# Attention output turned by 32x32 block transposes on VectorE, value bias folded into the output bias

## The diff under test

The copies to `au`, the eight `au` transposes and the four `at` transposes of each batch on TensorE, and the biased copies to `aT` on ScalarE are gone. VectorE transposes each 128x512 half of the weighted values from PSUM in blocks of 32x32 (`tq`), takes the reciprocals, divides, and transposes the 128x512 result back in blocks of 32x32 (`aT`). The channels of `aT` then stand in another order, and the output weights are loaded a second time in that order with eight DMAs. The value bias goes through the output weights once at the start and is added to the output bias. The `1/XS` fill of `vx` carries the factor that ScalarE applied.

```diff
-            pool.memset(vx[...], 1.0)
+            pool.memset(vx[...], 1.0 / XS)
...
+            by_quadrant = wo_t.rearrange("(k l i d) n -> l i d k n", l=2, i=4, d=HD)
+            for l in range(2):
+                for i in range(4):
+                    row = VW * i + HD * l
+                    sp.dma_start(wop32[row:row + HD, :, :], by_quadrant[l, i]).then_inc(s["wop_in"], 16)
...
 (ScalarE)
-                def sums(half):
-                    if c.real:
-                        wait(act, s["pv_done"], GROUPS * c.n + 2 * (half + 1))
-                        wait(act, s["tn_done"], TT * c.n)
-                        act.activation(au[:, 2 * half:2 * half + 2, :].rearrange("p g s -> p (g s)"), bank[:, 4, :],
-                                       ACT.Copy).then_inc(s["au_ready"], 1)
...
-                    wait(act, s["ta_done"], o.n + 1)
-                    wait(act, s["al_ready"], o.n)
-                    for k in range(KD):
-                        act.activation(aT[:, k, :], misc[1][:, k, :], ACT.Identity, scale=XS,
-                                       bias=bias_s[:, 4 + k:5 + k]).then_inc(s["aT_ready"], 1)
-                    wait(act, s["aT_ready"], 2 * (o.n + 1))
+                    wait(act, s["aT_ready"], o.n + 1)
...
 (VectorE: after gated_piece 7, and after route_logits)
+                def turned(half):
+                    if c.real:
+                        wait(dve, s["pv_done"], GROUPS * c.n + 2 * (half + 1))
+                        if half == 0:
+                            wait(dve, s["at_ready"], KD * c.n)
+                        dve.transpose(tq[:, 2 * half:2 * half + 2, :, :].rearrange("p g q c -> p (g q c)"), bank[:, 4, :]).then_inc(s["tq_ready"], 1)
...
 (VectorE: after maxima 2)
-                    wait(dve, s["ta_done"], o.n)
-                    for t in range(TT):
-                        ...
-                        dve.reciprocal(rec[:, t, :], heads[:, :, HD]).then_inc(s["rec_ready"], 1)
-                    for t in range(TT):
-                        ...
-                        dve.tensor_tensor(at[:, t, :]..., heads[:, :, 0:HD],
-                                          rec[:, t, :].unsqueeze(2).to_broadcast([P, H, HD]), ALU.mult).then_inc(s["at_ready"], 1)
+                    wait(dve, s["tq_ready"], 2 * (o.n + 1))
+                    dve.reciprocal(rec[:, :, :], tq[:, :, :, HD]).then_inc(s["rec_ready"], 1)
+                    wait(dve, s["rec_ready"], o.n + 1)
+                    wait(dve, s["aT_ready"], o.n)
+                    for half in range(KD):
+                        groups = slice(2 * half, 2 * half + 2)
+                        dve.tensor_tensor(at[:, half, :, :].rearrange("p q (l d) -> p l q d", l=2), tq[:, groups, :, 0:HD],
+                                          rec[:, groups, :].unsqueeze(3).to_broadcast([P, 2, QB, HD]), ALU.mult).then_inc(s["at_ready"], 1)
+                    wait(dve, s["at_ready"], KD * (o.n + 1))
+                    wait(dve, s["ah_ready"], o.n)
+                    wait(dve, s["al_ready"], o.n)
+                    dve.transpose(aT[:, :, :].rearrange("p k s -> p (k s)"), at[:, :, :, :].rearrange("p k q c -> p (k q c)")).then_inc(s["aT_ready"], 1)
...
 (TensorE)
+            def value_bias_out():
+                ...
+                for k in range(KD):
+                    mm = pe.matmul(bank[:, 7, 0:D], bvb[:, k, :], wo32[:, k, :], start=(k == 0), stop=(k == KD - 1))
+                mm.then_inc(s["bov_done"], 1)
...
-                        wait(pe, s["au_ready"], 2 * c.n + group // 2)
+                        wait(pe, s["tq_ready"], 2 * c.n + group // 2)
...
                 scores(c, 2)
-                attention_by_token(0)
                 scores(c, 3)
-                attention_by_token(1)
                 gate_up_piece(1)
                 scores(c, 4)
                 q_or_k(0)
                 gate_up_piece(2)
                 scores(c, 5)
                 q_or_k(1)
-                attention_transposed()
                 gate_up_piece(3)
```

More of the change, by code:

```diff
@@ L44 @@
 VW = 32
+QB = S // VW
 STACK = 3 * HD
@@ L107, in adaln_block @@
         bias_p = sb("bias_p", [P, 6])
-        bias_s = sb("bias_s", [P, 6])
+        bias_s = sb("bias_s", [P, 4])
         bo_bc = sb("bo_bc", [P, D])
@@ L147, in adaln_block @@
         nm = sb("nm", [H, S], F16)
-        au = sb("au", [P, 4, S])
-        rec = sb("rec", [P, TT, H])
-        at = sb("at", [P, TT, D])
+        tq = sb("tq", [P, GROUPS, QB, VW])
+        rec = sb("rec", [P, GROUPS, QB])
+        at = sb("at", [P, KD, QB, 2 * HD])
         aT = sb("aT", [P, KD, S])
@@ L169, in adaln_block @@
         gate_s, gate_m = xn2[0:B, :, :], h2T[0:B, :, :]
+        bvb = proj[:, 0, :].rearrange("p (k m) -> p k m", k=KD)
         th_e = sb("th_e", [P, S])
@@ L188, in adaln_block @@
         hf = [hT[:, :, :].rearrange("p k s -> p (k s)"), q32[:, :, :].rearrange("p k s -> p (k s)")]
-        gb_bc = at
-        x1l = au[:, :, :]
+        gb_bc = at[:, :, :, :].rearrange("p k q c -> p k (q c)")
+        x1l = tq[:, :, :, :].rearrange("p g q c -> p g (q c)")
         gbl = proj[:, :, :]
@@ L204, in adaln_block @@
         c32 = accf[:, o_c:o_c + KD * B].rearrange("p (k n) -> p k n", k=KD)
+        o_wop = o_c + KD * B
+        wop32 = accf[:, o_wop:o_wop + KD * D].rearrange("p (k n) -> p k n", k=KD)
         staged_gu = staged[:, 0:2 * KD * I].rearrange("p (g n) -> p g n", g=2 * KD)
@@ L212, in adaln_block @@
         gates_d = nc.dram_tensor("gates_scratch", [2, B, D], F32, kind="Internal").ap()
-        names = """c_in wmod_in wmod_rest_in wqkv_in wo_in bias_in bo_in bias_s_ready ident_ready tanhc_ready siluc_ready mod_done
+        names = """c_in wmod_in wmod_rest_in wqkv_in wo_in wop_in bias_in bo_in bias_s_ready ident_ready tanhc_ready siluc_ready mod_done
             modv_ready gr_ready gates_ready gates_out wsplit_h wsplit_l consts_ready pow_ready
@@ L220, in adaln_block @@
             qp_done q32_ready qh_ready ql_ready kp_done k32_ready kh_ready kl_ready vp_done v_ready
-            sc_done max_done nmt_done nm_ready scT_done exp_done pv_done au_ready tn_done rec_ready at_ready
-            ta_done aT_ready ah_ready al_ready op_done proj_ready gated_ready x1_ready
+            sc_done max_done nmt_done nm_ready scT_done exp_done pv_done tq_ready rec_ready at_ready
+            bvb_ready bov_done bov_ready aT_ready ah_ready al_ready op_done proj_ready gated_ready x1_ready
             st2_ready halves2_ready parts2_ready mv2_ready ve2_ready rs2_ready xn2_ready t2_done h2T_ready h2h_ready h2l_ready
@@ L382, in finish @@
             def finish(blk):
-                sp.dma_start(gb_bc[:, :, :].rearrange("p b d -> p (b d)"),
+                sp.dma_start(gb_bc.rearrange("p b d -> p (b d)"),
                              gates_d[1, bass.ds(2 * blk, 2), :].rearrange("b d -> (b d)").partition_broadcast(P)).then_inc(s["gb_in"], 16)
@@ L419, in _ @@
             pool.memset(kst[:, :, :, :].rearrange("p a b c -> p (a b c)"), MAXK).then_inc(s["consts_ready"], 1)
-            pool.memset(vx[:, :, :, :, :].rearrange("p a b c d -> p (a b c d)"), 1.0).then_inc(s["consts_ready"], 1)
+            pool.memset(vx[:, :, :, :, :].rearrange("p a b c d -> p (a b c d)"), 1.0 / XS).then_inc(s["consts_ready"], 1)
             def clear_acc():
                 pool.wait_ge(s["mod_done"], 3)
+                pool.wait_ge(s["bov_done"], 1)
                 pool.wait_ge(s["siluc_ready"], 1)
@@ L585, in iteration @@
                         act.wait_ge(s["modv_ready"], 2)
-                        act.wait_ge(s["bias_s_ready"], 3)
+                        act.wait_ge(s["bias_s_ready"], 2)
                     wait(act, s["t1_done"], n.n + 1)
@@ L653, in iteration @@
                 exponentials(5)
-                sums(0)
                 hidden_high(a, 7)
@@ L667, in iteration @@
                 exponentials(7)
-                sums(1)
                 if o.real:
@@ L674, in split_output_weights @@
             def split_output_weights():
+                act.wait_ge(s["wop_in"], 8 * 16)
                 act.wait_ge(s["wo_in"], 32)
-                act.activation(wo_h[:, :, :], wo32, ACT.Copy, scale=WS).then_inc(s["wsplit_h"], 1)
+                act.activation(wo_h[:, :, :], wop32, ACT.Copy, scale=WS).then_inc(s["wsplit_h"], 1)
                 act.activation(wr_h[:, :, :], wr32, ACT.Copy, scale=WS).then_inc(s["wsplit_h"], 1)
@@ L743, in modulation_and_weights @@
                 dve.wait_ge(s["bias_in"], 16)
-                for first, scale in ((0, QS), (2, XS), (4, XS)):
+                dve.tensor_copy(bvb[:, :, :], bias_p[:, 4:6].unsqueeze(2).to_broadcast([P, KD, P])).then_inc(s["bvb_ready"], 1)
+                for first, scale in ((0, QS), (2, XS)):
                     dve.tensor_scalar(bias_s[:, first:first + 2], bias_p[:, first:first + 2], scale, None,
@@ L775, in gates @@
                 dve.wait_ge(s["bo_in"], 16)
+                dve.wait_ge(s["bov_done"], 1)
```

(51 more changed lines are left out.)

## The program it belongs to

```python
h = layernorm(x) * (1 + ca) + sa                  # ca, sa: modulation by batch
q, k, v = heads(h @ w_qkv.T + b_qkv)              # 16 heads, head width 16
probs = softmax(q @ k.T / 4)
attn = merge_heads(probs @ v) @ w_o.T + b_o
x = x + ga * attn
h = layernorm(x) * (1 + cb) + sb
w = top_p_weights(softmax(h @ router_w.T), 0.9)   # [tokens, 8]
x = x + gb * sum(w[:, e:e+1] * ((silu(h @ gate_w[e].T) * (h @ up_w[e].T)) @ down_w[e].T) for e in range(8))
```

## The kernel as it stood

| what | value |
|---|---|
| median of 3 runs | 1385.17 us (1384.95 to 1389.62) |
| span of the profiled execution | 1387.2 us |
| PE busy | 1325.5 us (96%) |
| VectorE (DVE) busy | 951.4 us (69%) |
| ScalarE (ACT) busy | 613.8 us (44%) |
| GpSimd (POOL) busy | 274.6 us (20%) |
| chain that ended last | PE 83%, DVE 7%, ACT 4%, issue 3% |

### Profiler output for the unedited kernel

How to read it: one execution, slowest core, us unless ns; L and a number is a source line. 1 busy time by engine, 2 the same in 40 slices (tenths; PEclk the granted TensorE clock), 3 DMA queues, 4 the chain that set the end, 5 groups by cost and what they waited for, 6 DMA issues and landing times.

```text
span 1387.2 us, 28846 instructions
## 1 busy us (share of the span) xinstructions
PE 1325.5 (96%) x10312; PEld 853.1 (61%) x10312; DVE 951.4 (69%) x1874; ACT 613.8 (44%) x1133; POOL 274.6 (20%) x325
## 2 busy tenths in 40 slices
PE   4779999999999999989999999999999999999997
PEld 3347766666666667665555656665555656665655
DVE  4367777777777777666666666766666676666677
ACT  3466666666666666543333323332333333333321
POOL 4124333444444443240000000000000000000332
PEclk9589999999999999999999999999999999999999
DMA  6422222222222233001000100100010002000222
GB/s 187 103 66 66 66 66 67 65 65 65 65 65 65 65 97 72 13 9 47 0 0 1 45 0 0 45 0 0 0 45 0 0 1 90 0 0 1 76 91 92
DMA packets 81136, 62.33 MB, mean 45 GB/s; under 512 B 6944, under 2 KB 75200, under 8 KB 81088
## 3 DMA queue, kind: packets, MB, share of 16 engines
q1 hardware_dynamic: 81088, 61.69, 16.7%
HBM read 44.72 MB, written 16.81 MB: 44 GB/s over the span
## 4 chain that ended last, share of the span: by engine, by line
PE 83%; DVE 7%; ACT 4%; issue 3%; DMA 1%; POOL 1%; SPq 1%; DVEq 0%; ACTq 0%; POOLq 0%
PE bank L1067 74%; PE bank L1168 3%; PE bank L1132 3%; ACT prob L557 2%; DVE bn L781 1%; PE bank L1203 1%; PE bank L1178 1%; DVE sg_e L856 1%; ACT th_e L537 1%; PE bank L1151 1%; DVE hf_e L861 1%; DVE acc L872 1%; ACT au L566 1%; DVE parts L788 1%; DVE parts L785 1%
## 5 line engine op out<-in xcount | busy, mean ns | idle before, releaser
L1067 PE MATMUL bank<-h2h,gu_h 128*128 (+2 forms) x1280 | 431.2, 337 | 9.1 <-DVE hf_e L861 7.0
L1067 PE MATMUL bank<-h2h,gu_l 128*128 (+2 forms) x1280 | 430.6, 336 | 0.0
L1067 PE MATMUL bank<-h2l,gu_h 128*128 (+2 forms) x1280 | 430.6, 336 | 0.0
L1067 PE MATMUL bank<-dn_h,qst 128*128 128x256 f16 x768 | 209.3, 273 | 0.9 <-issue 0.9
L1007 DVE SCALAR_TENSOR_TENSOR prob<-prob,bank 128x512 f32<-128x512 f32 x192 | 131.4, 684 | 113.6 <-ACT prob L693 113.6
L1067 PE MATMUL bank<-dn_l,qst 128*128 128x256 f16 x768 | 209.3, 273 | 0.0
L1067 PE MATMUL bank<-dn_h,kst 128*128 128x256 f16 x768 | 209.3, 273 | 0.0
L693 ACT ACTIVATE prob<-bank 128x512 f32<-128x512 f32 x192 | 113.4, 591 | 195.9 <-PE bank L1067 195.5
L1067 PEld LDWEIGHTS bank<-h2h,gu_h 128*128 128x128 f16 x1280 | 125.0, 98 | 107.2 <-issue 18.8
L1067 PEld LDWEIGHTS bank<-h2h,gu_l 128*128 128x128 f16 x1280 | 125.2, 98 | 96.4
L1067 PEld LDWEIGHTS bank<-h2l,gu_h 128*128 128x128 f16 x1280 | 125.2, 98 | 80.1
(11 more groups left out here) (140 smaller groups left out, 2025.5 us busy)
## 6 DMA issues: line engine op xcount, KB each, us to landing
qst<-q_scratch SPq DMA_DIRECT2D x96, 64.0 KB, 3.0
kst<-k_scratch SPq DMA_DIRECT2D x96, 64.0 KB, 3.1
xa<-in_x SPq DMA_DIRECT2D x16, 256.0 KB, 3.8
staged<-in_gate_t SPq DMA_DIRECT2D x8, 512.0 KB, 4.0
staged<-in_up_t SPq DMA_DIRECT2D x8, 512.0 KB, 4.9
staged<-in_down_t SPq DMA_DIRECT2D x8, 512.0 KB, 5.8
xr<-in_x SPq DMA_DIRECT2D x16, 256.0 KB, 2.7
residual<-xr SPq DMA_DIRECT2D x16, 256.0 KB, 3.2
```

The source lines that it names most:

```text
L1067: mm = pe.matmul(dst, w, a, start=(i == 0), stop=(i == len(terms) - 1))
```

## Expected

TensorE was taken to bound the changed half of stage one, barely ahead of VectorE. About 0.4 us gained less 0.1 us lost gave 0.3 us an iteration, 5 us in sixteen: 1380 us, between 1368 and 1390.

## Measured

Change in run time: +0.82%.

The change made the kernel slower: 1398.2 us median (1396.33 to 1399.36) against 1385.14 us. The ratio, estimated over the single executions and not from the two medians, is 1.0082, 95% interval 1.0066 to 1.0097. The profiled executions differ by 10.5 us (span 1397.7 against 1387.2 us); the rest of the 13 us is spread between executions.

A forecast was written before the change was run, and what follows sets the result against it.

The forecast's parts named there:

- TensorE bounds the stretch barely, VectorE is close behind.: Stage one, the changed half of each iteration: TensorE busy 17.51 of 17.60 us, VectorE 15.12 us.
- The first two groups of removed transposes are hidden behind `hl`, which the q projection needs.: Ahead of the q projection: removing two `au` groups gains nothing, since GpSimd ends `hl` at 314.64 regardless.
- A 128x512 block transpose costs what a plain operation of that size does, 0.69 us.: VectorE, three new 128x512 transposes an iteration: each priced like a plain operation, 0.69 us.
- The named way to end slower: VectorE block transposes at twice 0.69 us add 2 us; some 0.6 us an iteration lost, 1395 us; slower by over 0.5%: 0.15.
- The block of reciprocal, divisions and turn back grows by about 0.7 us.: VectorE after the third maxima: reciprocals and divisions spanned 1.04 us; the new block grows by about 0.7 us.
- The next gate and up pieces come where they came before.: Stage one: VectorE's longer work eats its idle time, so the next gate and up pieces start no earlier.
- The last group of transposes brings 0.4 us, the other half loses 0.1 us.: Removing TensorE's `at` group keeps roughly 0.4 us; elsewhere a VectorE transpose replacing ScalarE's 0.63 us copy ends about 0.1 us later.
- The extra loads and the bias product at the start nearly hide.: Kernel start: the added loads and the bias product should cost almost nothing; no size given.

## Review

### Why the prediction was wrong

The prediction was 1380 us, 5 us faster, between 1368 and 1390; measured were 1398.2 us, 13 us slower. **The main cause is two divisions an iteration on VectorE that took 856 ns each instead of 420 ns**, because the change moved their large operand from PSUM to SBUF and they then ran beside GpSimd subtractions that also read SBUF. With the reciprocals alone put into PSUM they took 418 ns and the kernel 1388.35 us, ratio to before 1.0028 instead of 1.0082.

The Trainium skill, in "SBUF — State Buffer", section "Who interferes with whom", says that a VectorE instruction with two SBUF inputs contends with a GpSimd instruction that reads SBUF, and that the later one blocks until the earlier ends. The traces agree: 856 ns with both operands in SBUF beside GpSimd, 418 ns with one of them in PSUM beside the same GpSimd work, 421 ns with both in SBUF and GpSimd idle; and a first division that started 0.40 us after a GpSimd operation ended 0.27 us behind it.

Point by point (`hl` is the low fp16 part of the next batch's normalised input, a GpSimd subtraction; the gate and up pieces are the experts' products, eight to an iteration):

- *TensorE bounds the stretch barely, VectorE is close behind.* Right. After the change VectorE is busy 6.01 of the 6.30 us in which the loss lies, from the tanh of the first gate and up piece to the start of the third.
- *The first two groups of removed transposes are hidden behind `hl`, which the q projection needs.* Right. In the kernel with the reciprocals in PSUM the chain runs through `hl`, and the q projection starts 0.94 us after TensorE ran dry: 4.18 us after the tanh of the first gate and up piece, where it was 3.95 us before the change. Chain in order of time of that kernel (start us, us, what):

```profile
307.62 0.57 ACT hT L524
...
308.21 0.64 ACT hh L595
...
309.02 1.14 POOL hl L459
310.16 0.53 issue
310.69 2.79 PE bank L1089 x24
```

- *A 128x512 block transpose costs what a plain operation of that size does, 0.69 us.* Right: 0.71 us. The named way to end slower, a transpose at twice the price and 1395 us, did not happen. Its consequence did, VectorE setting the pace at a loss of 0.6 us an iteration (measured 0.77), but by another operation, so it is luck that 1395 us lies near the result.
- *The block of reciprocal, divisions and turn back grows by about 0.7 us.* **This is the step that failed.** It spanned 1.04 us before and 2.96 us after (317.96 to 320.92), 1.92 us more. The divisions were priced as those of before, whose operand came from PSUM; the prediction did not ask what GpSimd does at that time, although it had itself quoted the 1.16 us `hl` that runs beside them. With the reciprocals in PSUM the block spans 1.88 us (309.03 to 310.91), 0.84 us more than before: the price was nearly right for divisions that do not wait.
- *The next gate and up pieces come where they came before.* Missed for the same reason: the third one came 1.03 us later (6.30 against 5.27 us from the tanh of the first).
- *The last group of transposes brings 0.4 us, the other half loses 0.1 us.* Nearly right: behind the start of the third gate and up piece 0.38 us came back (11.35 to 10.97 us), and ahead of the weighted values of the third group 0.18 us were lost (11.04 to 11.22 us). With 1.03 us lost between them and 0.01 us elsewhere, the iteration that was cut is 0.84 us longer, where 0.3 us less was predicted.
- *The extra loads and the bias product at the start nearly hide.* Not tested apart. In the profiled executions the first run of `cum`, which VectorE does once a batch, started at 118.28 us before and 118.78 us after, but at 114.11 us with the same loads and the reciprocals in PSUM, so that start moves by more than this between kernels with the same loads.

Without the waiting divisions the steady iterations came out as forecast in direction, but not in size: 35.17 us each against 35.25 us before, a gain of under 0.1 us where 0.3 us was forecast. The work that TensorE was spared turned almost wholly into waits: in one such iteration it was busy 32.84 instead of 34.35 us and waited 2.3 instead of 0.8 us, 0.7 us of that for `hl`. Why the median of that kernel still lies 3.5 us above the one of before stays open. Its trace shows a late iteration of 36.77 us instead of 33.09 us, with 10 us of it at a granted clock of 0.50 after TensorE had been busy 3.13 of 6 us; the changed kernel with its slow divisions was busy 3.14 of 6 us at that place, kept 1.00 and took 33.70 us. Yet the trace with the late iteration as a whole is 1.9 us shorter than the one of before (1385.3 against 1387.2 us), because its first `cum` came 4.17 us earlier, and no run tests the late iteration by itself.

### What to carry to other kernels

When a change moves an operand of VectorE from PSUM to SBUF, look at what GpSimd does at that moment: here a division with both operands in SBUF took 421 ns while GpSimd was idle and 856 ns beside its reads of SBUF, and putting one small operand into PSUM was enough to bring that back to 418 ns. Work taken off a saturated engine is worth what its next wait allows, so follow the first piece behind the removed work to the input that it needs; here 0.95 us of TensorE's work stood in front of a piece that had to wait for `hl` anyway. And a gap opened on TensorE can cost a second time, through the clock that it is granted afterwards: after 1.11 busy us of 3.36 us it fell to 0.50, while after 3.14 of 6 us in another kernel it stayed at 1.00, so look at the granted clock behind a gap.

### What the runs showed of the hardware

- A transpose of 128x512 fp32 values in 32x32 blocks took VectorE 0.71 us, from PSUM and from SBUF alike.
- The blocking works both ways: `hid_el`, a GpSimd subtraction for the experts, took 0.85 us beside the divisions with both operands in SBUF and 0.67 us otherwise. In the trace the lost time appears as duration of the instruction, not as idle time, so no list of waits shows it; the spread of one form does (414 to 1128 ns for the division after the change, 414 to 422 ns with the reciprocals in PSUM).
- An operation with one SBUF tensor was slowed as well: the normalisation of the next batch, which the change pushed beside a `hid_el`, rose from a mean of 408 ns to 601 ns. It does not stand on the chain that ended last. The Trainium skill, in the same section, counts `tensor_scalar` among the operations that can contend with GpSimd. The trace agrees: that is the operation of the 601 ns.
- TensorE fell to a granted clock of 0.50 in the middle of a stage that otherwise ran at 1.00. With reciprocals, divisions and turn back moved to the end of the iteration before, it had been busy 1.11 of 3.36 us, with no single wait over 1.4 us, and the 3.28 us of work behind that ran at 0.50 in an iteration of 37.74 us.
